# A vision tower with one attention layer: order of a load, and another PSUM ring for the last chunk

**Trace summary.** One profiled execution on the slowest core, in us unless ns is written; L12 is line 12 of the kernel. 1 busy time (PEld: TensorE's weight loads), 2 busy tenths in 40 slices (PEclk: granted clock), 3 DMA queues, 4 the chain that ended last, 5 costly groups with the idle time before them and its releaser, 6 DMA issues.

```text
span 828.8 us, 28548 instructions
## 1 busy us (share of the span) xinstructions
PE 700.9 (85%) x12434; PEld 544.3 (66%) x12434; DVE 581.1 (70%) x1752; ACT 387.8 (47%) x694; POOL 32.3 (4%) x43
## 2 busy tenths in 40 slices
PE   4988957998999898897898868699878889978967
PEld 3765634786786685685685656377656778857745
DVE  5565697898996997897897698553665488594220
ACT  1455625556646655565542643452415243452331
POOL 7000000000000000000000000000000000000000
PEclk9999976899898798898686659787889789897998
DMA  7122200200201102102210221301030003030010
GB/s 278 55 78 89 100 1 12 101 3 22 92 4 45 68 4 68 58 3 81 59 47 1 80 70 35 86 5 36 2 100 5 21 2 100 14 89 13 25 35 11
DMA packets 29476, 41.40 MB, mean 50 GB/s; under 512 B 16053, under 2 KB 25407, under 8 KB 29224
## 3 DMA queue, kind: packets, MB, share of 16 engines
q1 hardware_dynamic: 29352, 39.58, 15.0%
HBM read 25.02 MB, written 14.55 MB: 48 GB/s over the span
## 4 chain that ended last, share of the span: by engine, by line
PE 54%; DVE 27%; issue 8%; ACT 5%; DMA 3%; SPq 2%; DVEq 0%; ACTq 0%
PE bank L620 29%; PE bank L621 25%; DVE suo L1811 5%; DVE suo L1819 4%; DVE prod L1688 1%; DVE gm L1846 1%; DVE din_m L1863 1%; DVE at L1775 1%; DVE xs L1707 1%; ACT din_m L1231 1%; DVE pv L1878 1%; DMA yin<-y_spill 1%; SPq L542 1%; DVE rdiag L1804 1%; DMA gone_s<-in_gone 1%
## 5 line engine op out<-in xcount | busy, mean ns | idle before, releaser
L1811 DVE SCALAR_TENSOR_TENSOR suo<-suo,rdiag 128x342 f32<-128x342 f32 (+5 forms) x360 | 131.1, 406 | 0.5
L1819 DVE TENSOR_TENSOR suo<-suo 128x342 f32<-128x342 f32 (+5 forms) x360 | 108.2, 342 | 0.0
L621 PE MATMUL bank<-gm 32*32 32x19 f32 x3072 | 68.8, 223 | 23.9 <-issue 14.4
L621 PEld LDWEIGHTS bank<-gm 32*32 32x32 f32 x3072 | 66.5, 163 | 27.4 <-issue 18.6
L621 PEld LDWEIGHTS bank<-left,tx 64*64 64x64 f32 x1920 | 59.4, 138 | 8.0 <-issue 6.0
L621 PE MATMUL bank<-tx,left 64*64 64x53 f32 x1920 | 62.0, 221 | 3.0 <-ACT tat L1320 3.0
L621 PEld LDWEIGHTS bank<-tx,left 64*64 64x64 f32 x1920 | 59.3, 137 | 6.7 <-issue 6.3
L620 PE MATMUL bank<-hn,wfc_s 128*128 128x296 f32 x192 | 59.0, 465 | 5.0 <-DVE hn L1968 5.0
L621 PE MATMUL bank<-left,tx 64*64 64x38 f32 x1920 | 61.7, 228 | 0.2
L1246 ACT ACTIVATE tx<-bank,block_s 32x912 f32<-32x912 f32 (+1 forms) x28 | 28.6, 1043 | 67.5 <-PE bank L621 67.3
L620 PE MATMUL bank<-wpr_s,hact 128*128 128x192 f32 (+1 forms) x288 | 55.5, 346 | 3.3 <-ACT hact L1373 2.2
(11 more groups left out here) (188 smaller groups left out, 1217.6 us busy)
## 6 DMA issues: line engine op xcount, KB each, us to landing
at_spill<-at SPq DMA_DIRECT2D x8, 888.0 KB, 3.9
atc<-at_spill SPq DMA_DIRECT2D x8, 888.0 KB, 5.4
pat<-in_patches SPq DMA_DIRECT2D x8, 864.0 KB, 5.0
h_spill<-hbuf SPq DMA_DIRECT2D x8, 222.0 KB, 4.5
gate_spill<-th SPq DMA_DIRECT2D x8, 222.0 KB, 2.4
y_spill<-yT SPq DMA_DIRECT2D x8, 222.0 KB, 2.5
out<-osb SPq DMA_DIRECT2D x16, 96.0 KB
wproj_s<-in_wkvrg SPq DMA_DIRECT2D x1, 1152.0 KB, 8.0
```

What stands on the lines that cost most here:

```text
L621: return nc.tensor.matmul(o, l, r, start=start, stop=stop, tile_position=at_tile)
L1811: stt(out=o_m[:, l, 0:N2 * k].rearrange("p (c i) -> p c i", i=k), in0=s_m[:, l, N2 + k, 0:k].unsqueeze(1).broadcast_to([128, N2, k]), scal ...
L1819: tt(rest, rest, o_m[:, l, 0:N2 * k].rearrange("p (c i) -> p c i", i=k), ALU.subtract).then_inc(fstep, 1)
```

**Timings so far.**

| what | value |
|---|---|
| time, median of 3 runs | 832.32 us (824.61 to 840.01) |
| time of the profiled execution | 830.57 us |
| its span, first to last instruction | 828.8 us |
| PE busy | 700.9 us (85%) |
| DVE busy | 581.1 us (70%) |
| ACT busy | 387.8 us (47%) |
| mean granted TensorE clock, share of full speed | 0.858 |
| chain that ended last: PE, DVE, issue, ACT, DMA | 54%, 27%, 8%, 5%, 3% |

**Reference program.**

```python
h = tokens(x)                                   # [64, 37, 192]
# inside the attention, with h normed:
Pv = jnp.linalg.solve(P, v_h)
y = jnp.einsum('bhts,bhsk->bhtk', A, Pv)
...
yn = (y - mu) / jnp.sqrt(var + eps)             # per head
yn = yn.reshape(Bb, Tt, Dd) * ln_w + ln_b
h = h + yn * g @ Wo
# the feed-forward layer
x = layernorm(h)
out = h + gelu(x @ W0.T + b0) @ W1.T + b1       # 192 -> 768 -> 192
```

**Change tried.** In each stage of `C_AFTER`, SyncE issues the load of the residual (`hin`) of chunk `d2 + 1` ahead of the stage's other transfers. For chunk 7 the products `gvar`, `wo`, `lmean` and `lvar` take slots of `ringh`. The output product of chunk 7 stands between the second and the third token block of chunk 6's `proj`. Chunk 7's `proj` begins with the product of the residual and the identity, waits for the gelu of each pair of hidden blocks by itself, and is copied out and stored block by block. `centre_h(7)` stands ahead of `copy_out(6)`. The functions on the readers' side wait by `cmade(key)` in the way shown for `inverse_std_y`.

```diff
@@ -428,22 +428,28 @@
                     add_s(f, j)
                 add_y(f, 0)
                 add_y(f, 1)
-            if d2 is not None:
+            if d2 is not None and d2 < NC - 1:
                 add_wo(d2)
             if d3 is not None:
                 add_fc(d3, 0)
-            if d2 is not None:
+            if d2 is not None and d2 < NC - 1:
                 add_lmean(d2)
             if d3 is not None:
                 add_fc(d3, 1)
-            if d2 is not None:
+            if d2 is not None and d2 < NC - 1:
                 add_lvar(d2)
             if d3 is not None:
                 add_fc(d3, 2)
-            if d1 is not None:
+            if d1 is not None and d1 < NC - 1:
                 add_gvar(d1)
             if d3 is not None:
                 add_proj(d3)
+
+
+        ringh.add(("gvar", NC - 1), (rsc_log, NC))
+        ringh.add(("wo", NC - 1), (h1_ready, NC))
+        ringh.add(("lmean", NC - 1), (hc_ready, NC))
+        ringh.add(("lvar", NC - 1), (rs2_log, NC))
 
         def wait_free(eng, ring, key):
             for freed in ring.before(key):
@@ -464,7 +470,14 @@
             return pair[2 + ringh.slot(key)]
 
         def cpair(key):
-            return pair[ringc.slot(key)]
+            return hpair(key) if key in ringh.index else pair[ringc.slot(key)]
+
+        def cring(key):
+            return ringh if key in ringh.index else ringc
+
+        def cmade(key):
+
+            return (ringh_made, ringh.made(key)) if key in ringh.index else (ringc_made, ringc.made(key))
 
         def embedding_over(eng):
 
@@ -602,15 +615,18 @@
             store_out(0)
             for i, (d1, d2, d3) in enumerate(C_AFTER):
                 f = c_solve(i)
+                if d2 is not None and d2 + 1 < NC:
+                    load_h(d2 + 1)
                 if f is not None:
                     store_y(f - DELAY)
                     if f - DELAY + 1 < NC:
                         load_at(f - DELAY + 1)
                     load_y(f - DELAY)
-                if d3 is not None:
+                if d3 is not None and d3 < NC - 1:
                     store_out(d3)
-                if d2 is not None and d2 + 1 < NC:
-                    load_h(d2 + 1)
+            for n, t0, nt in tokens(NC - 1):
+                sp.wait_ge(tokens_copied, n + 1)
+                sp.dma_start(out[TC * (NC - 1) + t0:TC * (NC - 1) + t0 + nt, :], osb[0:nt, n, :]).then_inc(out_stored, 16)
             sp.wait_ge(out_stored, 16 * NC * len(tokens(0)))
 
         @block.tensor
...
@@ -893,25 +909,25 @@
             def attention_out(c):
                 key = ("wo", c)
                 pe.wait_ge(z_ready, c + 1)
-                wait_free(pe, ringc, key)
+                wait_free(pe, cring(key), key)
                 for half in range(2):
                     last = two_halves(cpair(key)[0:HD, half, 0:TC], wo_s[:, :, HD * half:HD * (half + 1)], z_k[:, c % 2])
-                last.then_inc(ringc_made, 1)
+                last.then_inc(cmade(key)[0], 1)
 
             def per_head(c):
                 key = ("gvar", c)
                 pe.wait_ge(sqc_ready, c + 1)
-                wait_free(pe, ringc, key)
+                wait_free(pe, cring(key), key)
                 for half in range(2):
                     last = mm(cpair(key)[0:HD, half, 0:TC], blocks_s[:, 0:HD], sqc_k[:, half, :])
-                last.then_inc(ringc_made, 1)
+                last.then_inc(cmade(key)[0], 1)
 
             def per_token(c, what, ready, x):
                 key = (what, c)
                 pe.wait_ge(ready, c + 1)
-                wait_free(pe, ringc, key)
+                wait_free(pe, cring(key), key)
                 mm(cpair(key)[0:HD, 0, 0:TC], means_s[:, 0, 0:HD], x[:, 0, :], True, False)
-                mm(cpair(key)[0:HD, 0, 0:TC], means_s[:, 0, 0:HD], x[:, 1, :], False, True).then_inc(ringc_made, 1)
+                mm(cpair(key)[0:HD, 0, 0:TC], means_s[:, 0, 0:HD], x[:, 1, :], False, True).then_inc(cmade(key)[0], 1)
 
             def ffn_in(c, j):
                 key = ("fc", c, j)
...
@@ -923,18 +939,37 @@
                     last = two_halves(cpair(key)[:, n, 0:TC], wfc_s[:, :, 128 * f:128 * (f + 1)], hn_k[:, c % 2])
                 last.then_inc(ringc_made, 1)
 
-            def ffn_out(c):
+            def ffn_out(c, some=(0, 1, 2)):
                 key = ("proj", c)
-                wait_free(pe, ringc, key)
-                pe.wait_ge(hact_ready, FC // 2 * (c + 1))
+                if 0 in some:
+                    wait_free(pe, ringc, key)
+                    pe.wait_ge(hact_ready, FC // 2 * (c + 1))
 
                 for n, t0, nt in tokens(c):
+                    if n not in some:
+                        continue
                     dst = cpair(key)[0:nt, n // 2, D * (n % 2):D * (n % 2 + 1)]
                     for f in range(FC):
                         mm(dst, hact[:, f, t0:t0 + nt], wpr_s[:, f, :], f == 0, False)
                     for half in range(2):
                         last = mm(dst[:, HD * half:HD * (half + 1)], h1_k[:, c % 2, half, t0:t0 + nt], idb_s[:, half, :], False, half == 1)
-                last.then_inc(ringc_made, 1)
+                if 2 in some:
+                    last.then_inc(ringc_made, 1)
+
+            def ffn_out_by_tokens(c):
+
+                key = ("proj", c)
+                wait_free(pe, ringc, key)
+                for n, t0, nt in tokens(c):
+                    dst = cpair(key)[0:nt, n // 2, D * (n % 2):D * (n % 2 + 1)]
+                    for half in range(2):
+                        mm(dst[:, HD * half:HD * (half + 1)], h1_k[:, c % 2, half, t0:t0 + nt], idb_s[:, half, :], half == 0, False)
+                    for f in range(FC):
+                        if n == 0 and f % 2 == 0:
+                            pe.wait_ge(hact_ready, FC // 2 * c + f // 2 + 1)
+                        last = mm(dst, hact[:, f, t0:t0 + nt], wpr_s[:, f, :], False, f == FC - 1)
+                    if n > 0:
+                        last.then_inc(tokens_made, 1)
 
             pe.wait_ge(wtok_loaded, 16)
             pe.wait_ge(rows_zeroed, 1)
@@ -1039,7 +1074,7 @@
                 ffn_in(0, j)
             ffn_out(0)
 
-            for i, (d1, d2, d3) in enumerate(C_AFTER):
+            for i, (d1, d2, d3) in enumerate(C_AFTER[:-2]):
                 f = c_solve(i)
                 if f is not None:
                     for part in range(6):
@@ -1072,8 +1107,18 @@
                     per_head(d1)
                 if f is not None:
                     apply_a(f, 1)
-                if d3 is not None:
+                if d3 is not None and i < len(C_AFTER) - 3:
                     ffn_out(d3)
+
+            c = NC - 1
+            ffn_out(c - 1, (0, 1))
+            attention_out(c)
+            ffn_out(c - 1, (2,))
+            per_token(c, "lmean", h1_ready, h1_k[:, c % 2])
+            per_token(c, "lvar", sq2_ready, sq2_k)
+            for j in range(3):
+                ffn_in(c, j)
+            ffn_out_by_tokens(c)
 
 
         @block.scalar
...
@@ -1339,7 +1384,7 @@
 
             def inverse_std_y(c):
                 key = ("gvar", c)
-                act.wait_ge(ringc_made, ringc.made(key))
+                act.wait_ge(*cmade(key))
                 if c > 0:
                     act.wait_ge(yn_ready, c)
                 a(rsc[:, :, :], cpair(key)[0:HD, :, 0:TC], ACT.Ln, bias=eps_s[0:HD, 1:2]).then_inc(rsc_log, 1)
...
@@ -1976,6 +2021,14 @@
                 for n, _, nt in tokens(c):
                     last = nc.vector.tensor_copy(osb[0:nt, n, :], cpair(key)[0:nt, n // 2, D * (n % 2):D * (n % 2 + 1)])
                 last.then_inc(osb_ready, 1)
+
+            def copy_out_by_tokens(c):
+                key = ("proj", c)
+                dve.wait_ge(out_stored, 16 * 3 * c)
+                for n, _, nt in tokens(c):
+                    dve.wait_ge(tokens_made, n // 2 + 1)
+                    nc.vector.tensor_copy(osb[0:nt, n, :], cpair(key)[0:nt, n // 2, D * (n % 2):D * (n % 2 + 1)]
+                                          ).then_inc(tokens_copied, 1)
 
             embedded(0)
             prepare_weights()
@@ -2277,10 +2330,10 @@
             normalise_y(7)
             gate_y(7)
             residual(7)
+            centre_h(7)
             copy_out(6)
-            centre_h(7)
             normalise_h(7)
-            copy_out(7)
+            copy_out_by_tokens(7)
 
 
 def kernel(**inputs):
```

More of the change, by code:

```diff
@@ L276, in vit_tower @@
         y_loaded, gate_loaded, hin_loaded = sem("y_loaded"), sem("gate_loaded"), sem("hin_loaded")
-        ringc_made = sem("ringc_made")
+        ringc_made, tokens_made, tokens_copied = sem("ringc_made"), sem("tokens_made"), sem("tokens_copied")
         sqc_ready, rsc_log, rsc_ready = sem("sqc_ready"), sem("rsc_log"), sem("rsc_ready")
@@ L1947, in residual @@
                 key = ("wo", c)
-                dve.wait_ge(ringc_made, ringc.made(key))
+                dve.wait_ge(*cmade(key))
                 dve.wait_ge(hin_loaded, 64 * (c + 1))
```

**Estimate beforehand.** Bound: VectorE's ordered pivots with TensorE waiting behind the main loop, then a serial TensorE, VectorE, ScalarE chain for chunk 7. Terms -3.7, -1.5, -1.05, -0.6, -0.8 sum to -7.7 us: 832.3 to about 825, range 817 to 832.

**After the run.** Run time went down by 1.6%.

| what | before | after |
|---|---|---|
| time, median of 20 runs | 832.32 us (824.61 to 840.16) | 823.08 us (811.88 to 828.42) |
| ratio of the times, 95% interval | | 0.9839 (0.9804 to 0.9875) |
| the profiled execution's time and span | 830.57 / 828.8 us | 826.45 / 824.7 us |

The account below looks back on a forecast made before the run.

Parts of the forecast that it names:

- the early load: Stage behind the main loop: chunk 3's residual load at the front removes VectorE's 3.74 us wait; -3.7 us.
- the strongest way to a slower kernel: TensorE's clock stays at its lower level through the last product and the early 3.7 us is lost: about 836 us.
- The output product inside the product in front: Last chunk: output product goes ahead of the third token block, mean's product starts at about 800.25, not 801.78; -1.5 us.
- The wait for the last gelu: Last chunk: identity products fill the 1.09 us wait for the last gelu; -1.05 us.
- The copy and the last stores: Kernel's end: 0.88 us copy shrinks to the third block, -0.6; two of three output issues go ahead, -0.8 us.
- No gain expected from the load in the later stages: Later stages: the residual waits for TensorE, not for the load, so nothing was expected there.

**Why the prediction was right, and where its terms were off.**

The prediction was 825 us with a range of 817 to 832, as a sum of -7.7 us; 823.08 us was measured, 9.2 us below the median before, and about 13 us below by the ratio of 0.9839. The direction held, the move stayed below 2%, and each wait that the prediction named went. But the sum was too small, since one term left out more than a third of what its wait cost. That the median lies within 2 us of the forecast is in part luck: in the traces, the two stretches in which the edits act lost 13.2 us.

**The main cause.** In a stage behind the main loop, the load of chunk 3's residual (`hin`) used to be issued last, and both VectorE and TensorE stood still for it. The stretch of this stage, from the issue of the store of chunk 4's `y` to the first transpose of factor 7, fell from 33.1 to 25.5 us with the load at the front, the largest part of the gain; with that edit alone it fell to 26.8 us and the kernel ran at 0.9907 of its time (0.9872 to 0.9941), and with all the other edits but not this one it stayed at 33.2.

**The step that was mis-sized: the early load, put at -3.7 us.** It measured -6.3 us by itself and -7.6 in the whole change. The prediction priced only VectorE's idle time of 3.74 us. It left out that TensorE had paused too, for 5.33 us, and came back with a granted clock of 0.50: the mean's passes took 2.26 us instead of 1.21, the next feed-forward passes 3.54 instead of 2.16, and later steps hang on them. From the mean's product to the head variance's it took 11.76 us before, and 9.36 with the load at the front, with or without the other edits. When filler products kept TensorE busy over the same wait, with the load still late, the clock stayed at 1.00 and this part took 9.37 us, though VectorE waited 4.06 us as before. So the late load cost 3.9 us in front of the mean's product and 2.4 behind it by the clock. Of the 1.3 us that the whole change gained over this, 1.05 us lie behind the head variance's product, where the clock was at 0.61 over 4 us before and at 1.00 after; with the load alone at the front it was low there too, at 0.56, so this part is not put down to the load. The Trainium skill, "TensorE: Matmul & The Clock Gate", Part 1, says that throttled is the default state and that activity releases it; the trace agrees, with 0.50 behind the pause of 5.33 us and 1.00 behind the one of 1.50. The prediction named the clock as the strongest way to a slower kernel, with chunk 7's last product at the lower level; that product ran at 1.00, in 7.36 us against 7.41 before. The clock counted elsewhere, and the other way.

**The output product inside the product in front, put at -1.5 us,** measured -2.1: from the end of `z` to the feed-forward part of chunk 7 it took 10.64 us instead of 12.77, and as much with the edits to chunk 7's ring and order kept alone. The prediction added the durations of two groups of passes, 2.2 and 2.65 us, but such groups overlap at their seams: from the start of the output product to the start of the mean's it took 4.50 us, 0.35 less. The other 0.28 us come from the start of the output product, 0.20 us behind the end of `z`; the forecast had it 0.48 us behind. In the kernel before, TensorE stood idle for 1.74 us in front of the mean's product, and the copy of chunk 6 out of PSUM was what it waited for last; with the other ring and the new order this idle time is gone, and the product follows the third block of chunk 6 at once.

**The wait for the last gelu, put at -1.05 us.** It went: the identity's passes follow the feed-forward ones at once. From the start of the feed-forward passes to the start of chunk 7's last product the time fell by 2.26 us, from 10.03 to 7.77. Of this, 1.26 us are the wait and its seam. The other 1.00 us lies in the 24 feed-forward passes: 7.94 us instead of 8.94, for the time at the clock of 0.50 was shorter. With the edits to chunk 7's ring and order kept alone, and the same TensorE work up to there, it was 8.94. That 1 us is not put down to an edit.

**The copy and the last stores, put at -0.6 and -0.8 us,** measured -0.58 (from the last product's start to the end of its copy, 8.33 to 7.75 us) and -0.89 (from there to the end, 2.75 to 1.86 us). The stretch from the issue of chunk 7's `y` store to the end of `z` was 0.2 us longer, which makes the tail's -5.65 us.

**No gain expected from the load in the later stages:** from the transpose of factor 7 to the store of chunk 7's `y` it was 144.86 us before and 144.84 after.

What the medians show of all this depends on the executions: the profiled one of after came 9.16 us late to the point from which the edits act, with a granted clock of 0.88 instead of 1.00 in its first 100 us. The two changed stretches, -13.2 us in sum, leave that out, but they too hold some 2 us (1.05 and 1.00) at places where the clock differed and no run ties that to an edit; without them it is 11.2 us.

**What to carry to other kernels.**

Put a load that has long been possible ahead of transfers that wait for late results: in a queue that runs in order its place is its time. When a wait is priced, look at TensorE in the same stretch; if it pauses too, the products behind the pause can run at half speed. Here the late load, with 3.74 us in VectorE's idle column, cost 6.3 us. To compare two kernels whose runs spread by 2%, cut both traces at the same instructions and compare stretch by stretch.

**What the runs showed of the hardware.**

A pause of TensorE had the granted clock at 0.50 behind it when it was 5.33 us (the kernel before) and 5.50 us (all edits but the early load), and one of 1.50 us had not. Shorter pauses can do it as well: with the load alone at the front, a pause of 2.90 us behind some short products had 0.56 behind it, and in the whole change the same pause of 2.90 us had 1.00. So the same instructions may meet either level. The Trainium skill, "Perfetto Trace Analysis", section Matmul Optimizations, advises that products be executed back to back in batches, as the engine scales its power by its use; the run with filler products is that advice at its plainest: 16 passes more, and 2.4 us less right behind the pause that they filled.
